# Where finished rows are normalised, and where operand sums are kept, in a Strassen-Winograd down product

## The chip, the core and the metric

One NeuronCore of a Trainium2 chip runs the whole kernel. Its engines each work through a queue of their own, in order: TensorE (PE) multiplies, VectorE (DVE) and ScalarE (ACT) and GpSimd (POOL) work on tiles, and SyncE (SP) issues most of the DMAs; semaphores tie the queues together. The metric is the device time of one execution in microseconds. Three runs of the kernel before had a median of 1727.24 us (1727.08 to 1728.93).

## The reference

2048 tokens of width 1024 pass an attention layer with one head of width 256 and a layer norm, then a gated feed-forward net with 4-bit weights and a second layer norm, all in fp32:

```python
x = _layernorm(x + attention(x))          # q, k, v of width 256, softmax, Wo
Wg, Wu, Wd = dequant(gate), dequant(up), dequant(down)   # 1024x2752, 1024x2752, 2752x1024
h = silu(x @ Wg) * (x @ Wu)               # 2048 x 2752
out = _layernorm(x + h @ Wd)              # (v - mean) / sqrt(var + 1e-5), by rows of 1024
```

The change lies in the last line: in the product `h @ Wd` (the down product) and in the norm of its rows.

## The kernel before, in words

Matmuls keep fp32 accuracy by splitting each operand into a high part and a rest, and by three passes: high times high, high times rest, rest times high (lines 90 to 92). ACT writes the high part of a tile (`c_s<-`, line 1296, or `e_T<-`/`e_B<-`, line 1256), DVE then the rest (lines 1302 and 1261).

The feed-forward products use the Strassen-Winograd scheme: seven products of half-size blocks, P1 to P7, instead of eight. The down product works on 2048 tokens as eight pairs of 128-token tiles, and cuts the 2816 inner rows into 11 runs. It goes over the eight token pairs four times (four visits), so there are 32 pairs in all, numbered 0 to 31 here. A pair of the first visit takes two runs, each later pair three. The results of a pair's products are added into its two row tiles `e_y`, which wait in SBUF through all four visits; after the fourth visit a row tile is complete, and is normalised and stored.

What runs for one pair, engine by engine:

- **PE** (`tensor`, from line 1840) does the products in a cycle: P5, P2, P7 of the pair, P1 and P6 of the next pair, then P4 and P3 of the pair. A product is nine matmuls (six in the first visit). It waits for its split block, for its split weights, and for an accumulator bank. P4 adds into the bank of P7, so it waits until DVE has added P7 into `e_y`.
- **POOL** (`gpsimd_third`) forms the four operand sums of the next pair: s1, s2, s3 (`sums_first`, lines 1313, 1317, 1320; they feed P5, P6, P7) and s4 (`sums_last`, line 1336; it feeds P3). They lie in four tiles `c_sf`, one for each sum, so that a sum of a pair overwrites that of the pair ahead and waits (`before`) until DVE has split that one. A tile holds four runs. In the last visit POOL also adds the kept product P1 into the rows (lines 1522 to 1526), and computes the scale of two finished row tiles (`rstd`, four operations on one column each, lines 560 to 565).
- **ACT** (`scalar`) goes product by product. After product n-1 it makes high parts of weights that fall there, then the high part of the block of product n+3, three products ahead. In the last visit it normalises finished rows (`finish_rows`, line 1617), and there it waits until POOL's scale is there.
- **DVE** (`vector`) goes in the same order: it adds product n-1 into the rows (line 1706), makes the rests of weights and of the block of product n+3, and at two places of a cycle the statistics of a row tile (line 552).
- **SP** (`sync_third`) issues, in one queue, the loads of weights (line 1231), of `h` (line 1201), and the stores of finished rows (line 1459). A store waits until its row is normalised, and what is behind it in the queue waits as well. The rows of pair j-2 are stored at the end of step j.

Weights change only at some pairs. In the last visit pairs 27 and 30 are the first with a new run of weights, so that ACT and DVE split seven new tiles around each of the cycles 26 and 29.

The order is written out by hand in these loops; no planner is at work.

Of the kernel before, what the change touches and what calls it, by code (L numbers as in the profile page):

```python
# [34 lines left out]
HALVES = TOKENS // HALF  # L35
QUAD = KT // 2
# [893 lines left out]
PRODUCTS = HALVES * IN_HALF  # L930
# [3 lines left out]
DEEP, VISITS = 3, 4  # L934
INNER = SLOTS // 2
TOKEN_PAIRS = NKEY // 2
FIRST_PAIR = HALVES * SLOTS
# [15 lines left out]
def product(n):  # L953

    if n >= PRODUCTS:
        i = n - PRODUCTS
        if i < 2:
            return ("P1", "P6")[i], HALVES, FIRST_PAIR
        j, s = (i - 2) // 7, (i - 2) % 7
        if j == PAIRS - 1:  # L960
            return LAST_CYCLE[s], HALVES, FIRST_PAIR + j
        return CYCLE[s], HALVES, FIRST_PAIR + j + (s in (3, 4))
    h, i = n // IN_HALF, n % IN_HALF
    if i in (REST_FIRST, REST_SUM, REST_SECOND, REST_FOURTH):
        return {REST_FIRST: "R1", REST_SUM: "R3", REST_SECOND: "R2", REST_FOURTH: "R4"}[i], h, h * SLOTS + TILES
    if i < 2:
        return ("P1", "P6")[i], h, h * SLOTS
    j, s = (i - 2) // 7, (i - 2) % 7
    return CYCLE[s], h, h * SLOTS + j + (s in (3, 4))


def position(name, h, j):

    if name[0] == "R":
        return h * IN_HALF + {"R1": REST_FIRST, "R3": REST_SUM, "R2": REST_SECOND, "R4": REST_FOURTH}[name]
    if name in ("P1", "P6") and j == 0:
        return h * IN_HALF + (name == "P6")
    s = (LAST_CYCLE if h == HALVES and j == PAIRS - 1 and name not in ("P1", "P6") else CYCLE).index(name)
    return h * IN_HALF + 2 + 7 * (j - (name in ("P1", "P6"))) + s


def block_of(n):

    if n >= PRODUCTS:
        return HALVES * BLOCKS_IN_HALF + n - PRODUCTS
    h, i = n // IN_HALF, n % IN_HALF
    if i == REST_SUM:
        i = REST_FIRST
    elif i == REST_FOURTH:
        i = REST_SECOND  # L990
    return h * BLOCKS_IN_HALF + i - (i > REST_SUM)
# [11 lines left out]
def full(jj):  # L1003

    return jj + 1 - (jj >= TILES) - (jj >= SLOTS + TILES) if jj >= 0 else 0
# [6 lines left out]
def of_pair(jj):  # L1012

    return divmod(jj - FIRST_PAIR, TOKEN_PAIRS)
# [24 lines left out]
def depth(jj):  # L1039

    return len(window(jj - FIRST_PAIR)) if jj >= FIRST_PAIR else QUAD
# [71 lines left out]
class Products:  # L1113
# [163 lines left out]
    def source(self, n):  # L1277

        name, h, jj = product(n)
        a11, a12, a21, a22 = self.blocks(jj)  # L1280
        direct = {"P1": a11, "P2": a12, "P4": a22, "R1": a11, "R2": a12}
        if name in direct:
            return direct[name], None
        k = {"P5": 0, "P6": 1, "P7": 2, "P3": 3}[name]
        return self.sf[k][:, 0:depth(jj), :], k

    def block_hi(self, act, n):
        b, jj = block_of(n), product(n)[2]
# [15 lines left out]

    def sums_first(self, pool, jj):

        base, k = 4 * (full(jj) - 1), depth(jj)
        a11, _, a21, a22 = self.blocks(jj)
        s1, s2, s3 = (self.sf[i][:, 0:k, :] for i in range(3))
        pool.wait_ge(self.wf_in[jj % 2], 16 * weight_loads(jj))  # L1310
        if jj:
            pool.wait_ge(self.slo_done, self.before("P5", jj))
        pool.tensor_tensor(out=s1, in0=a21, in1=a22, op=ALU.add).then_inc(self.s_step, 1)  # L1313
        pool.wait_ge(self.s_step, base + 1)
        if jj:
            pool.wait_ge(self.slo_done, self.before("P6", jj))
        pool.tensor_tensor(out=s2, in0=s1, in1=a11, op=ALU.subtract).then_inc(self.s_step, 1)
        if jj:
            pool.wait_ge(self.slo_done, self.before("P7", jj))
        pool.tensor_tensor(out=s3, in0=a11, in1=a21, op=ALU.subtract).then_inc(self.s_step, 1)  # L1320

    @staticmethod
    def before(name, jj):

        if jj > FIRST_PAIR:
            return block_of(position(name, HALVES, jj - 1 - FIRST_PAIR)) + 1
        h, j = jj // SLOTS, jj % SLOTS
        return block_of(position(name, h, j - 1) if j else position(name, h - 1, TILES - 1)) + 1

    def sums_last(self, pool, jj):  # L1330

        k = depth(jj)
        pool.wait_ge(self.s_step, 4 * (full(jj) - 1) + 2)
        if jj:
            pool.wait_ge(self.slo_done, self.before("P3", jj))
        pool.tensor_tensor(out=self.sf[3][:, 0:k, :], in0=self.blocks(jj)[1], in1=self.sf[1][:, 0:k, :],
                           op=ALU.subtract).then_inc(self.s_step, 1)

    def place(self, tc):
# [210 lines left out]
    def scalar(self, act):  # L1550
        ps = self.ps
        for n in range(ALL):
            name, h, jj = product(n - 1) if n else (None, 0, 0)
            s, bank = jj % 2, 3 * (jj % 2)
            if name:
                act.wait_ge(self.ready, n)
            if name == "P1" and h == HALVES:
                if of_pair(jj)[0] == 0:
                    tp = of_pair(jj)[1]

                    act.wait_ge(self.c12_done, FIRST_PAIR - 2 if tp < 2 else FIRST_PAIR)
                    act.wait_ge(self.c22_done, full(FIRST_PAIR - 3 if tp < 2 else FIRST_PAIR - 1))
                    act.wait_ge(self.c21_done, full(FIRST_PAIR - 3 if tp < 2 else FIRST_PAIR - 1))
                    act.activation(self.p1[tp][:, :], ps[:, bank, :], ACT.Copy).then_inc(self.p1s_done, 1)
            elif name in ("P1", "R1"):
                if jj >= 2:
                    if is_rest(jj - 2):
                        act.wait_ge(self.c12_done, jj - 1)
                    else:
                        act.wait_ge(self.c21_done, full(jj - 2))  # L1570
                act.activation(self.p1s[s][:, :], ps[:, bank, :], ACT.Copy).then_inc(self.p1s_done, 1)
            elif name == "P2" and h < HALVES:
                if jj >= 2:
                    act.wait_ge(self.h0_done, jj - 1)
                    if is_rest(jj - 2):
                        act.wait_ge(self.h1_done, jj - 1)
                act.activation(self.g0[s][:, :], ps[:, bank, :], ACT.Silu).then_inc(self.g0_done, 1)
            elif name == "R2":
                act.wait_ge(self.h0_done, jj - 1)
                act.activation(self.g0[s][0:REST, :], ps[REST:P, bank, :], ACT.Silu).then_inc(self.g0_done, 1)  # L1580
            if n < PRODUCTS:
                for tc in turns_at(n):
                    self.tokens_hi(act, tc)
            for r, operand in splits_at(n):
                self.third_hi(act, r, operand)
            if makes_block(n + 3):
                self.block_hi(act, n + 3)
            if 2 <= n <= PRODUCTS + 1:
                name, _, jj = product(n - 2)
                s = jj % 2  # L1590
                if name == "P3":
                    act.wait_ge(self.c12_done, jj + 1)
                    act.activation(self.c12[s][:, :], self.c12[s][:, :], ACT.Silu).then_inc(self.s12_done, 1)
                elif name == "R4":
                    act.wait_ge(self.c12_done, jj + 1)
                    act.wait_ge(self.h0_done, jj + 1)
                    act.activation(self.g0[s][0:REST, :], self.c12[s][REST:P, :], ACT.Silu).then_inc(self.s12_done, 1)
            if 1 <= n <= TT:
                self.attn.normalise(CHUNKS - 1, n - 1)
            if n > PRODUCTS and product(n - 1)[0] in ("P5", "P7"):  # L1600

                jj = product(n - 1)[2] - 2
                if jj >= FIRST_PAIR and of_pair(jj)[0] == VISITS - 1:
                    self.finish_rows(act, 2 * of_pair(jj)[1] + (product(n - 1)[0] == "P7"))
        for t in LAST_ROWS[0:3]:
            self.finish_rows(act, t)
        t = LAST_ROWS[3]
        act.wait_ge(self.rstd_done, row_order(t))
        act.activation(self.y[t][:, 0:BANK], self.y[t][:, 0:BANK], ACT.Identity, scale=self.rstd[:, t:t + 1],
                       bias=self.neg_mean[:, t:t + 1]).then_inc(self.last_normed[0], 1)  # L1610
        act.wait_ge(self.last_normed[0], 1)
        act.dma_start(self.d["out"].rearrange("(n p) h -> n p h", p=P)[t][:, 0:BANK], self.y[t][:, 0:BANK]
                      ).then_inc(self.stored, 16)
# [360 lines left out]
```

## Time and profile before

| | |
|---|---|
| Median of three runs | 1727.24 us |
| Profiled execution: its own time, its span | 1731.59 us, 1729.8 us |
| PE busy in the span | 1671.5 us (97%) |
| DVE busy | 1311.4 us (76%) |
| POOL busy | 840.7 us (49%) |
| ACT busy | 600.5 us (35%) |
| Chain that ended last | PE 75%, DVE 8%, DMA 6%, POOL 6%, issue 3% |

PE's share is a mean over stages. In the page's row of 40 slices PE stands at 9 tenths or 8 nearly everywhere, and DVE falls and rises between 4 and 9. So the down product has to be read by itself: it fills the span from 1280.6 us to its end, its first visit up to about 1364 us and its last visit from about 1595 us. A cycle of seven products with nine matmuls takes PE 14.36 us where nothing holds it up. Cycle 27 means here the seven products that begin with P5 of pair 27.

### The profile page before, as it was taken

To read this page: it belongs to the slowest core of one execution; us is meant where nothing else is said; L and a number is where in the kernel's file an instruction comes from. 1 tells how busy PE (TensorE), PEld (TensorE's weight loads), DVE (VectorE), ACT (ScalarE), POOL (GpSimd) and SP (SyncE) were. 2 spreads that over 40 slices of the span, in tenths; PEclk is the share of its full clock that TensorE was granted. 3 is DMA by queue.
4 is the path that set the end of the run, shared out by engine and by line. 5 is a ranking of instruction groups with operands and counts; after the bars stand their busy time and mean duration, and the time that the engine had idled before them with its cause. 6 is when DMAs were issued, how large, how long until landed. Compare 5 with 4: busy or idle time off the path is not lost.

```text
span 1729.8 us, 22011 instructions
## 1 busy us (share of the span) xinstructions
PE 1671.5 (97%) x7680; PEld 1378.8 (80%) x7680; DVE 1311.4 (76%) x1758; ACT 600.5 (35%) x1022; POOL 840.7 (49%) x815
## 2 busy tenths in 40 slices
PE   8999899989999999999999999999999999999986
PEld 7888677767888888877888888888878888888764
DVE  7666787775878887545679888988779777778987
ACT  4223242333533333223443323333245333333343
POOL 4233534573456654543236665776623332224665
PEclk9999999999999999999999999999999999999999
DMA  6666545756435654345434555555576333333333
GB/s 212 223 200 207 201 164 195 263 214 246 168 130 174 196 199 132 146 171 183 148 138 173 186 192 192 201 181 174 181 257 228 112 98 115 99 98 122 122 128 140
DMA packets 111886, 298.72 MB, mean 173 GB/s; under 512 B 11509, under 2 KB 35281, under 8 KB 105376
## 3 DMA queue, kind: packets, MB, share of 16 engines
q1 hardware_dynamic: 84816, 198.34, 33.1%
q0 software_dynamic: 26384, 95.57, 16.5%
q10 hardware_dynamic: 576, 3.41, 0.6%
q8 instruction: 62, 1.02, 0.2%
q14 instruction: 48, 0.39, 0.1%
HBM read 202.04 MB, written 95.50 MB: 172 GB/s over the span
## 4 chain that ended last, share of the span: by engine, by line
PE 75%; DVE 8%; DMA 6%; POOL 6%; issue 3%; ACT 1%; SPq 0%; POOLq 0%; DVEq 0%; ACTq 0%
PE ps L90 25%; PE ps L91 25%; PE ps L92 25%; DMA d_sz<-table_up,idx_in 1%; DMA c_xe<-x_scratch 1%; PE ps L1350 1%; POOL b_x L699 1%; DVE c_s L1302 1%; DVE b_stats L552 1%; DMA xe_scratch<-b_xe 1%; DVE b_pt_lo L785 1%; DMA d_sz<-table_gate,idx_in 1%; DVE d_val L158 1%; DMA xe_scratch<-c_xe 1%; DMA b_x<-x 1%
## 5 line engine op out<-in xcount | busy, mean ns | idle before, releaser
L1296 ACT ACTIVATE c_s<-c_sf 128x512 fp32r<-128x512 f32 (+2 forms) x296 | 168.8, 571 | 361.1 <-PE ps L92 274.4
L1302 DVE TENSOR_TENSOR c_s<-c_sf,c_s 128x512 fp32r<-128x512 f32 (+2 forms) x296 | 226.7, 766 | 85.6 <-ACT c_s L1296 81.2
L90 PE MATMUL ps<-c_T,c_s 128*128 128x512 f32 x680 | 266.7, 392 | 5.1 <-DVE c_s L1302 5.1
L91 PE MATMUL ps<-c_T,c_s 128*128 128x512 f32 x680 | 265.6, 391 | 0.0
L92 PE MATMUL ps<-c_T,c_s 128*128 128x512 f32 x680 | 265.4, 390 | 0.0
L90 PE MATMUL ps<-c_B,c_s 128*128 128x512 f32 x528 | 207.2, 392 | 0.0
L92 PE MATMUL ps<-c_B,c_s 128*128 128x512 f32 x528 | 206.4, 391 | 0.0
L91 PE MATMUL ps<-c_B,c_s 128*128 128x512 f32 x528 | 206.3, 391 | 0.0
L1706 DVE TENSOR_TENSOR e_y<-ps,e_y 128x512 f32<-128x512 f32 x192 | 131.1, 683 | 50.4 <-PE ps L92 49.9
L1302 DVE TENSOR_TENSOR c_s<-c_wf,c_s 128x512 fp32r<-128x512 f32 x130 | 121.4, 934 | 51.8 <-ACT c_s L1296 50.8
L90 PEld LDWEIGHTS ps<-c_T,c_s 128*128 128x128 f32 x680 | 128.1, 188 | 32.8 <-DVE c_s L1302 6.0
L92 PEld LDWEIGHTS ps<-c_T,c_s 128*128 128x128 f32 x680 | 128.0, 188 | 27.0
L91 PEld LDWEIGHTS ps<-c_T,c_s 128*128 128x128 f32 x680 | 128.1, 188 | 26.6
L90 PE MATMUL ps<-e_T,c_s 128*128 128x512 f32 x352 | 138.5, 393 | 9.5 <-DVE e_y L1706 8.8
L1296 ACT ACTIVATE c_s<-c_wf 128x512 fp32r<-128x512 f32 x130 | 81.9, 630 | 162.0 <-PE ps L92 144.4
L92 PE MATMUL ps<-e_T,c_s 128*128 128x512 f32 x352 | 137.8, 392 | 0.0
L91 PE MATMUL ps<-e_T,c_s 128*128 128x512 f32 x352 | 137.7, 391 | 0.0
L1313 POOL TENSOR_TENSOR c_sf<-c_wf 128x512 f32<-128x512 f32 x42 | 63.4, 1509 | 115.6 <-DMA c_wf<-w_in 89.8
L158 DVE TENSOR_TENSOR d_val<-d_q,d_sz 128x896 f32<-128x896 uint8 (+2 forms) x70 | 105.5, 1511 | 15.9 <-DMA d_sz<-table_gate,idx_in 6.8
L92 PEld LDWEIGHTS ps<-c_B,c_s 128*128 128x128 f32 x528 | 99.0, 187 | 21.9
L91 PEld LDWEIGHTS ps<-c_B,c_s 128*128 128x128 f32 x528 | 99.1, 188 | 21.2
L90 PEld LDWEIGHTS ps<-c_B,c_s 128*128 128x128 f32 x528 | 99.1, 188 | 21.1
(191 smaller groups left out, 3731.0 us busy)
## 6 DMA issues: line engine op xcount, KB each, us to landing
c_wf<-w_in SPq DMA_DIRECT2D x42, 1024.0 KB, 7.1
hs<-c_h SPq DMA_DIRECT2D x88, 256.0 KB, 2.8
w_in<-d_val POOLq DMA_DIRECT2D x48, 448.0 KB, 6.5
c_hf<-hs SPq DMA_DIRECT2D x19, 768.0 KB, 4.8
a_x_f<-xT SPq DMA_DIRECT2D x32, 256.0 KB, 6.7
b_x<-x SPq DMA_DIRECT2D x16, 512.0 KB, 8.0
x_scratch<-b_x SPq DMA_DIRECT2D x16, 512.0 KB, 3.2
c_xs<-xe_scratch SPq DMA_DIRECT2D x8, 1024.0 KB, 6.2
```

Of the source, the lines that this page charges most:

```text
L90: pe.matmul(out, lhs[0], rhs[0], start=first, stop=False, skip_group_check=chained)
L91: pe.matmul(out, lhs[0], rhs[1], start=False, stop=False, skip_group_check=chained)
L92: return pe.matmul(out, lhs[1], rhs[0], start=False, stop=last, skip_group_check=chained)
L158: dve.tensor_tensor(out=self.val[u % 3][0:rows, 0:width], in0=self.q[u % 2].bitcast(U8)[0:rows, 0:width], in1=self.sz[u % 2].bitcast(U8)[0 ...
L552: ins = dve.bn_stats(stats[:, h, :], x[:, h * BANK:(h + 1) * BANK])
L699: pool.tensor_tensor(out=x[:, t, :], in0=x[:, t, :], in1=self.bo[:, :], op=ALU.add).then_inc(self.bo_added, 1)
L785: dve.tensor_tensor(self.pt_lo[:, k % 4, :], ps[:, self.pt_bank(k), :], self.pt_hi[:, k % 4, :].bitcast(F32), ALU.subtract).then_inc(self. ...
L1296: act.activation(self.s_hl[b % 4][:, 0, 0:depth(jj), :], src, ACT.Copy).then_inc(self.shi_done, 1)
L1302: dve.tensor_tensor(self.s_hl[b % 4][:, 1, 0:k, :], src, self.s_hl[b % 4][:, 0, 0:k, :].bitcast(F32), ALU.subtract).then_inc(self.slo_done, 1)
L1313: pool.tensor_tensor(out=s1, in0=a21, in1=a22, op=ALU.add).then_inc(self.s_step, 1)
L1350: tr = pe.transpose(self.ps[:, turn_bank(tc), t * P:(t + 1) * P], self.xs[n % ROWS_RING][:, t, i * P:(i + 1) * P], self.keep["ident"][:, :])
L1706: dve.tensor_tensor(y, ps[:, bank, :], y, ALU.add).then_inc(done, 1)
```

## The change

Two edits. The first sets where ACT normalises finished rows. Before, the two row tiles of pair j-2 are normalised in cycle j behind P5 and behind P7. Now they are normalised behind P6 (which is of pair j+1) and behind P4, which is four products later for the first and three for the second. In the last cycle, which has only five products, the places stay behind P5 and P7.

The second sets where POOL's sums of the first visit lie. There a pair uses two of the four runs of a `c_sf` tile. Now pairs 1, 3, 5 and 7 use the upper half of each tile and the even pairs the lower half, so that a sum of pairs 2 to 7 waits for the split of the pair two ahead of it (`jj - 2`), and no longer for that of the pair just ahead. Pair 1 waits for what pair 0 waits for. From the second visit on nothing of this changes.

```diff
-        return self.sf[k][:, 0:depth(jj), :], k
+        return self.sum_place(k, jj), k
+
+    def sum_place(self, k, jj):
+
+        at = QUAD // 2 * (FIRST_PAIR < jj < FIRST_PAIR + TOKEN_PAIRS and jj % 2 != FIRST_PAIR % 2)
+        return self.sf[k][:, at:at + depth(jj), :]
...
-        s1, s2, s3 = (self.sf[i][:, 0:k, :] for i in range(3))
+        s1, s2, s3 = (self.sum_place(i, jj) for i in range(3))
...
     def before(name, jj):
 
+
+        if FIRST_PAIR + 1 < jj < FIRST_PAIR + TOKEN_PAIRS:
+            return block_of(position(name, HALVES, jj - 2 - FIRST_PAIR)) + 1
+        if jj == FIRST_PAIR + 1:
+            jj -= 1
         if jj > FIRST_PAIR:
...
-        pool.tensor_tensor(out=self.sf[3][:, 0:k, :], in0=self.blocks(jj)[1], in1=self.sf[1][:, 0:k, :],
+        pool.tensor_tensor(out=self.sum_place(3, jj), in0=self.blocks(jj)[1], in1=self.sum_place(1, jj),
                            op=ALU.subtract).then_inc(self.s_step, 1)
...
-            if n > PRODUCTS and product(n - 1)[0] in ("P5", "P7"):
-
-                jj = product(n - 1)[2] - 2
-                if jj >= FIRST_PAIR and of_pair(jj)[0] == VISITS - 1:
-                    self.finish_rows(act, 2 * of_pair(jj)[1] + (product(n - 1)[0] == "P7"))
+            if n > PRODUCTS:
+
+                name, _, jj = product(n - 1)
+                j = jj - FIRST_PAIR - (name == "P6")
+                even, odd = ("P5", "P7") if j == PAIRS - 1 else ("P6", "P4")
+                if name in (even, odd) and j - 2 >= PAIRS - TOKEN_PAIRS:
+                    self.finish_rows(act, 2 * of_pair(FIRST_PAIR + j - 2)[1] + (name == odd))
```

In ACT's queue this is, in cycle 28 before, from the block of P6 of pair 29 (`c_sf_118`) on. `c_s` are the split blocks, `c_hf` the loaded tiles of `h`, `e_y_168` and `e_y_169` the two row tiles of pair 26; the `c_hf_121` row directly behind the first `e_y` is the block of P4 of pair 28.

```order
L1296 ACTIVATE c_s_111<-c_sf_118 128x384
L1617 ACTIVATE e_y_168<-e_y_168,e_neg_mean,e_rstd 128x1024
L1296 ACTIVATE c_s_112<-c_hf_121 128x384
L1296 ACTIVATE c_s_113<-c_sf_120 128x384
L1617 ACTIVATE e_y_169<-e_y_169,e_neg_mean,e_rstd 128x1024
L1296 ACTIVATE c_s_114<-c_sf_117 128x384
L1296 ACTIVATE c_s_111<-c_hf_122 128x384
L1296 ACTIVATE c_s_112<-c_sf_119 128x384
L1256 ACTIVATE e_B_154<-e_B_154 128x512
```

And the same stretch of ACT's queue now; `e_B_154` is the weight tile B11, whose high part is made for the first time for P1 of pair 30.

```order
L1301 ACTIVATE c_s_111<-c_sf_118 128x384
L1301 ACTIVATE c_s_112<-c_hf_121 128x384
L1301 ACTIVATE c_s_113<-c_sf_120 128x384
L1301 ACTIVATE c_s_114<-c_sf_117 128x384
L1301 ACTIVATE c_s_111<-c_hf_122 128x384
L1628 ACTIVATE e_y_168<-e_y_168,e_neg_mean,e_rstd 128x1024
L1301 ACTIVATE c_s_112<-c_sf_119 128x384
L1628 ACTIVATE e_y_169<-e_y_169,e_neg_mean,e_rstd 128x1024
L1256 ACTIVATE e_B_154<-e_B_154 128x512
```

Both `e_y` rows moved down, past four blocks and past three; the blocks kept their order, and the second `e_y` row now stands directly ahead of `e_B_154`. The queues of PE, DVE, POOL and SP hold the same instructions in the same order as before.

## Rows read from the trace of the kernel before

**Rows 1.** Busy time by stretch, cycles 25 to 30: stretch, length, engines, clock, DMA.

```profile
1609.64:1624.00 14.36, 14.36 (x64) 11.82 (x63) 12.37 (x21) 3.68 (x7) 9.75 (x9) 1.00 0.29 91
1624.00:1638.36 14.36, 14.36 (x64) 11.82 (x63) 12.95 (x18) 8.35 (x14) 10.27 (x14) 1.00 0.49 168
1638.36:1656.22 17.86, 15.23 (x64) 11.60 (x63) 16.30 (x27) 6.73 (x12) 11.04 (x16) 1.00 0.41 137
1656.22:1672.40 16.18, 14.62 (x64) 11.74 (x63) 12.77 (x22) 5.61 (x9) 12.10 (x16) 1.00 0.32 113
1672.40:1688.60 16.20, 14.51 (x64) 11.64 (x63) 13.97 (x20) 7.36 (x13) 12.12 (x16) 1.00 0.53 173
1688.60:1707.10 18.50, 15.29 (x65) 11.71 (x64) 16.93 (x28) 7.39 (x13) 11.69 (x16) 1.00 0.30 115
```

**Rows 2.** Waits, 1590 to 1730: us in total, times, longest.

```profile
PE ps L90 <- DVE e_y L1706: 6.7, 5, 1.7
PE ps L90 <- DVE c_s L1302: 3.0, 4, 1.4
...
ACT c_s L1296 <- POOL c_sf L1317: 18.1, 6, 4.8
ACT e_y L1617 <- POOL e_neg_mean L565: 15.6, 8, 2.8
...
DVE c_s L1302 <- ACT c_s L1296: 7.0, 5, 2.4
DVE e_T L1261 <- ACT e_T L1256: 2.9, 2, 1.5
```

**Rows 3.** Timeline of PE, cycle 28: start, duration, idle before, releaser.

```profile
1668.22 0.47 PE L90 MATMUL ps<-e_T,c_s 128*128 128x512 f32 x1 [1.56 <-DVE e_y L1706]
```

**Rows 4.** Timeline of ACT, cycle 28.

```profile
1661.18 0.53 ACT L1296 ACTIVATE c_s<-c_sf 128x384 fp32r<-128x384 f32 x1 [4.15 <-POOL c_sf L1317]
1663.83 1.24 ACT L1617 ACTIVATE e_y<-e_y,e_neg_mean,e_rstd 128x1024 f32<-128x1024 f32 x1 [2.12 <-POOL e_neg_mean L565]
1664.97 0.51 ACT L1296 ACTIVATE c_s<-c_hf 128x384 fp32r<-128x384 f32 x1
```

**Rows 5.** Timeline of DVE, cycle 28.

```profile
1661.74 0.75 DVE L1302 TENSOR_TENSOR c_s<-c_sf,c_s 128x384 fp32r<-128x384 f32 x1 [0.92 <-ACT c_s L1296]
1662.41 0.68 DVE L1706 TENSOR_TENSOR e_y<-ps,e_y 128x512 f32<-128x512 f32 x1
1665.51 0.56 DVE L1302 TENSOR_TENSOR c_s<-c_hf,c_s 128x384 fp32r<-128x384 f32 x1 [2.42 <-ACT c_s L1296]
...
1667.43 0.65 DVE L1706 TENSOR_TENSOR e_y<-ps,e_y 128x512 f32<-128x512 f32 x1
```

**Rows 6.** Timeline of SP's queue behind cycle 28.

```profile
1667.03 0.98 SPq L1459 DMA_DIRECT2D out<-e_y  x2
1668.11 1.10 SPq L1231 DMA_DIRECT2D e_B<-wa  x1
```

**Rows 7.** Instructions on tile e_B, 1590 to 1730: its loads.

```profile
DMA to landing us min/median/max: 2.5/3.0/6.3
```

**Rows 8.** DMA issues, 1590 to 1730: queue, count, KB, median us to landing.

```profile
e_B<-wa SPq DMA_DIRECT2D x2, 256.0 KB, 4.5
```

**Rows 9.** Timeline of POOL, pairs 28 and 29.

```profile
1653.11 1.01 POOL L1336 TENSOR_TENSOR c_sf<-c_hf,c_sf 128x384 f32<-128x384 f32 x1 [4.67 <-DVE c_s L1302]
...
1659.88 1.22 POOL L1317 TENSOR_TENSOR c_sf<-c_sf,c_hf 128x384 f32<-128x384 f32 x1
```

**Rows 10.** Timelines of PE, DVE and POOL at the first visit's start.

```profile
1288.27 0.47 PE L90 MATMUL ps<-e_T,c_s 128*128 128x512 f32 x1 [2.10 <-DVE e_y L1706]
...
1286.36 1.17 DVE L1633 TENSOR_TENSOR c_h<-c_g,c_c 64x512 f32<-64x512 f32 x1
...
1281.70 1.06 POOL L1313 TENSOR_TENSOR c_sf<-c_hf 128x256 f32<-128x256 f32 x1 [7.55 <-DVE c_s L1302]
```

**Rows 11.** Busy time of PE by stretch there: length, busy, clock, DMA.

```profile
1288.00:1292.00 4.00, 3.73 (x10) 0.61 0.92 273
1296.00:1300.00 4.00, 4.00 (x20) 1.00 1.05 400
```

**Rows 12.** Instructions on tile c_sf, 1590 to 1730: ns min/median/max.

```profile
L1302 DVE TENSOR_TENSOR c_s<-c_sf,c_s x31: 540/755/1700, 1590.6 to 1711.4; 128x384 fp32r<-128x384 f32 x31
```

More of the change, by code:

```diff
@@ L1305, in sums_first @@
     def sums_first(self, pool, jj):
-        base, k = 4 * (full(jj) - 1), depth(jj)
+        base = 4 * (full(jj) - 1)
         a11, _, a21, a22 = self.blocks(jj)
-        s1, s2, s3 = (self.sf[i][:, 0:k, :] for i in range(3))
+        s1, s2, s3 = (self.sum_place(i, jj) for i in range(3))
         pool.wait_ge(self.wf_in[jj % 2], 16 * weight_loads(jj))
@@ L1330, in sums_last @@
     def sums_last(self, pool, jj):
-        k = depth(jj)
         pool.wait_ge(self.s_step, 4 * (full(jj) - 1) + 2)
```

## The prediction

> **What bounds the kernel now.** I read the busy time by stretch first, then the list of waits, then one cycle in the timelines, engine by engine.
>
> The stretches [rows 1] are cycles of the down product. In cycles 25 and 26 PE is busy for all of the 14.36 us. From cycle 27 on a cycle takes 17.86, 16.18, 16.20 and 18.50 us, 68.74 together, for the same matmuls; four cycles at PE's own pace would be 57.44. So 11.3 us are lost there, and the clock stands at 1.00 in each of these rows, so it isn't the clock. In the first visit PE waits once, 2.10 us at 1288 [rows 10]. Nowhere else in the down product is there anything that this change could give back.
>
> The list of waits [rows 2] gives PE's nine stalls: five behind DVE's adds (6.7 us), four behind DVE's splits (3.0). DVE in turn waited for ACT (7.0 and 2.9), and ACT for POOL, in two places: for the sum s2 (18.1) and, at the normalising, for the scale (15.6).
>
> Cycle 28 shows how these hang together. s2 of pair 29 is done at 1659.88 + 1.22 = 1661.10 [rows 9], and ACT makes its block at 1661.18. Next in ACT's queue stands the first row tile of pair 26: it waits 2.12 us for POOL, starts at 1663.83, and only at 1664.97 does the block of P4 follow [rows 4]. DVE, in its own order, needs this block before it may add P7. It waits 2.42 us, splits at 1665.51, does a row's statistics, and adds P7 at 1667.43 [rows 5]. P4 accumulates onto P7's bank and starts at 1668.22, 1.56 us late [rows 3]. The bound is thus a chain POOL, ACT, DVE, PE, and what ACT waits for in it, the scale, is needed by no product.
>
> **The change part by part.** *Normalising later.* Ten activations of 1.24 us move (two for each of the pairs 24 to 28); the two of the last cycle stay. Behind P6 and P4 their scale has been there for some time: in cycle 28 the first would stand behind P6, 4.1 us (two products of 14.36 / 7 = 2.05 us) after the end of P7. ACT itself is busy for 5.6 to 8.4 us of a cycle [rows 1], and its blocks run three products ahead, so 1.24 us there delays no block that is due: price nothing, covered by these 6 us.
>
> What goes is DVE's wait. In cycle 28 the block of P4 would be made right behind that of P6, at some 1661.7, half a microsecond long. DVE's add at 1662.41 is followed by the split at about 1663.0 and no longer at 1665.51. P7 is then added by 1664.9 + 0.65 = 1665.6, and PE would want P4 at 1668.22 - 1.56 = 1666.66. That stall is gone with 1.1 us to spare.
>
> What is late next is DVE itself. Its busy time by cycle is 16.30, 12.77, 13.97, 16.93 [rows 1]: over PE's 14.36 in cycles 27 and 30, where it also splits the seven new weight tiles. I take the larger of the two for each cycle: 16.30 + 14.36 + 14.36 + 16.93 = 61.95 against 68.74, a gain of 6.8 us. The upper end is that DVE's work flows over from one cycle into the next: then it is only the sum of DVE, 59.97, a gain of 8.8, and with cycle 26 counted in (12.95 + 59.97 = 72.92 against 83.10) 10.2. The lower end is below.
>
> *SP's queue.* The stores of finished rows wait for the normalising, and the next loads of weights stand behind them. This counts once, behind cycle 28, where B11 for P1 of pair 30 follows the two stores [rows 6]. It was issued 1668.11 - 1656.22 = 11.9 us after the cycle began. Now the second row tile is normalised behind P4, which ends 6 x 2.05 = 12.3 us into the cycle; a block (0.5), the activation (1.24) and a store's issue (half of 0.98) make it 14.6. The load lands after 2.5 to 6.3 us [rows 7], 4.5 in the median of the two loads of this kind [rows 8]: at 17.1, 19.1 or 20.9. Then follow the tile's high part, its rest and the block's rest, some 0.6 us each by splits of like shape [rows 4, 5, 12]: ready at 18.9, 20.9 or 22.7. P1 is due at 14.36 + 3 x 2.05 = 20.5. So it is late by 0, 0.4 or 2.2 us. A stall of 2.10 us was followed by a stretch at 0.61 of the clock, so near the level of 1.2 GHz for most of it, and ten matmuls in 4 us where later twenty ran [rows 10, 11]; that is another 4 x 0.39 = 1.6. Ends: nothing and 3.8. I take 0.6, near the median, with a little for DVE's work that has piled up meanwhile. The loads behind cycles 26 and 29 have slack: their tiles are split only in the cycle that follows.
>
> *Sums of the first visit.* POOL stood 7.55 us before s1 of pair 1, waiting for a DVE split and not for the load [rows 10]; these sums can now run sooner. But PE doesn't wait for sums there. Its one stall follows DVE's add of P6. Just ahead of that add DVE took 1.17 us for a product of 64x512, where an add of twice the rows takes 0.68 [rows 5, 10], and POOL was at its sums in that time. If POOL has finished by then, 0.5 us go, and with a stall of 1.6 the clock may stay up (1.6 more): a gain of 2.1. If POOL's sums meet DVE's splits a few microseconds sooner, 0.5 is lost. I take 0, the row that it is nearest to being PE's, which has no wait but this one. From pair 2 on POOL's freedom is hidden behind PE, which doesn't wait in the visit's rest; without that cover it would cost nothing either, as sums only come earlier.
>
> Sum: 6.8 - 0.6 + 0 = 6.2 us. The profiled execution took 1731.59, so 1725.4 for such a one; it stands 4.35 above the median of the runs. From that median, 1727.24 - 6.2 = 1721.0 us.
>
> **The rivals.** *DVE's work flows over.* For: DVE works three products ahead where it can, and cycles 26, 28 and 29 have 0.4 to 1.6 us to spare, so that 27 and 30 need not take their full 16.30 and 16.93. Against: DVE can't add what PE hasn't done, and P4 leaves it only two products. Then the gain is 8.8, up to 10.2: 1718.4, down to 1717.0.
>
> *Stores hold up the weights.* For: B11 is already late in its cycle, and it goes later. Against: by then the `h` loads that shared the DMA engines with it have landed. With the landing at 6.3 us and the clock down the gain is 6.8 - 3.8 = 3.0: 1724.2.
>
> *DVE and POOL get into each other's way (slower).* The splits of `c_sf` took from 540 to 1700 ns for one shape [rows 12]: short where POOL stands, long where it works. POOL is busy 11.0 to 12.1 us of a cycle now [rows 1]; the cycles get shorter, its work doesn't. The place is DVE's 28 block splits of cycles 27 to 30. If each took 0.31 us more, DVE's 59.97 would be 68.74 again and the gain nil; from there on it is a loss. If they rose by 0.45 each (12.6 us) the time would be 59.97 + 12.6 - 68.74 = 3.8 longer: 1731.0. Against: what POOL does first in a cycle, s4, waits for DVE's split of P3, so that the two meet at the same places as before, whatever the cycle's length. By the Trainium skill (SBUF — State Buffer, "Who interferes with whom") a VectorE instruction with both inputs in SBUF and a GpSimd instruction that reads SBUF take turns, and the second to start waits for the whole of the first; the longest and shortest split here agree with that. By this rule a split could wait for a whole sum, which speaks for this rival if the two meet anew.
>
> *No change.* POOL's chain could hold instead: s4, the three adds, s1 and s2 must be done before P6's block, and ACT waited 18.1 us for s2. From s4 to s2's end it is 1653.11 to 1661.10, 8.0 us [rows 9], and s4 may start when P3's block is split, which runs three products ahead. P6 stands eight products behind that, 16.4 us. So it has 8 us of room, and the wait of ACT is one that PE doesn't feel. Then: 1727.2.
>
> **How the numbers follow.** My forecast 55%, the flow over 20%, the stores 14%, slower 6%, no change 5%. What a measurement of this kernel can tell from no change is about 0.2%, 3.45 us: faster means below 1723.8, slower above 1730.7. The forecast and the flow over are faster, and of the stores' case a third: 0.79. Slower 0.06, the rest 0.15. The range reaches from 1714.9 (10.2 and the first visit's 2.1) to 1726.5, just short of no change: 1715 to 1726.5.
>
> **What would show it.** Right: in the changed profile cycles 28 and 29 take 14.4 to 15.5 us and 27 and 30 less than 17; ACT's waits at the normalising (15.6) are nearly nil; PE's remaining stalls in the last visit are behind DVE's splits, in cycles 27 and 30; DVE's wait for ACT shrinks to what the B11 load makes it. The stretch at 1288 to 1292 stays as it is. Wrong: cycles that keep 16 us with DVE busy all through (contention), a stall of 2 us or more at P1 of pair 30 with ACT waiting for the load (the stores), or a stall at P6 with ACT waiting for s2 (POOL's chain).

## The result and the profile after

The changed kernel takes 1721.99 us in the median of seven runs (1717.85 to 1723.09), the kernel before 1728.09 in seven beside it (1725.95 to 1731.42). The ratio is 0.9956, with a 95% interval of 0.9944 to 0.9968: 6.1 us by the medians, where 6.2 were forecast. The profiled execution of the changed kernel took 1723.09 us (span 1721.3), 8.50 less than that of before.

Where these 8.50 us come from is read first in the busy time by stretch. These are cycles 26 to 30, and they answer to [rows 1] (stretch, length, then busy time and instructions of PE, PEld, DVE, ACT and POOL, then the clock, DMA share, GB/s).

```profile
1622.96:1637.32 14.36, 14.36 (x64) 11.82 (x63) 14.09 (x21) 8.07 (x14) 10.79 (x15) 1.00 0.41 134
1637.32:1652.40 15.08, 14.82 (x65) 11.66 (x64) 15.01 (x24) 7.16 (x12) 11.35 (x15) 1.00 0.48 170
1652.40:1666.76 14.36, 14.36 (x65) 11.81 (x64) 13.38 (x23) 5.84 (x9) 12.80 (x17) 1.00 0.36 129
1666.76:1681.79 15.03, 14.63 (x65) 11.70 (x63) 12.26 (x20) 7.21 (x14) 11.74 (x15) 1.00 0.62 210
1681.79:1698.63 16.84, 15.06 (x65) 11.60 (x63) 16.74 (x28) 7.83 (x12) 12.20 (x16) 1.00 0.28 95
```

Cycles 27 to 30 take 61.31 us together, where they took 68.74: 7.43 us. Cycle 27 begins 1.04 us earlier (1637.32 against 1638.36), which comes from the first visit and is followed up below (the stall there ends 0.43 us later than before, and 1.47 are gained behind it). The rest, from the start of cycle 31 to the end of the span, is 22.67 against 22.70. 7.43 + 1.04 + 0.03 is the whole difference.

The list of waits of the changed kernel, 1590 to 1730, answers to [rows 2] (us in total, times, longest).

```profile
ACT c_s L1301 <- POOL c_sf L1322: 15.8, 5, 4.5
...
ACT e_B L1256 <- DMA e_B<-wa: 4.2, 1, 4.2
...
ACT e_y L1628 <- POOL e_neg_mean L565: 3.4, 3, 1.5
...
DVE e_B L1261 <- ACT e_B L1256: 2.7, 1, 2.7
...
PE ps L90 <- DVE c_s L1307: 2.0, 3, 1.4
...
DVE c_s L1307 <- ACT c_s L1301: 1.3, 2, 0.9
...
PE ps L90 <- DVE e_y L1717: 1.0, 2, 0.6
```

PE's waits fell from 9.7 us in nine to 3.0 in five. ACT's wait for the scale fell from 15.6 to 3.4: 1.20 and 0.65 in the last cycle, whose places the change keeps, and 1.51 behind it, at the rows that are finished last. DVE's wait for ACT's blocks fell from 7.0 to 1.3. ACT's long wait for the sum s2 is still there (15.8), and it costs PE nothing, as before. What is new is a wait of ACT for the load of B11, 4.2 us, and behind it one of DVE, 2.7.

Cycle 28 shows the chain of the prediction cut. The timelines of ACT and DVE there answer to [rows 4, 5]:

```profile
1657.39 0.53 ACT L1301 ACTIVATE c_s<-c_sf 128x384 fp32r<-128x384 f32 x1 [4.18 <-POOL c_sf L1322]
1657.82 0.51 ACT L1301 ACTIVATE c_s<-c_hf 128x384 fp32r<-128x384 f32 x1
...
1663.39 1.23 ACT L1628 ACTIVATE e_y<-e_y,e_neg_mean,e_rstd 128x1024 f32<-128x1024 f32 x1
...
1665.43 1.23 ACT L1628 ACTIVATE e_y<-e_y,e_neg_mean,e_rstd 128x1024 f32<-128x1024 f32 x1
```

```profile
1659.22 0.54 DVE L1307 TENSOR_TENSOR c_s<-c_hf,c_s 128x384 fp32r<-128x384 f32 x1
...
1661.12 0.65 DVE L1717 TENSOR_TENSOR e_y<-ps,e_y 128x512 f32<-128x512 f32 x1
```

The block of P4 now follows that of P6 with no gap (1657.39, 1657.82). DVE splits it at 1659.22 without a wait, where it had waited 2.42 us, and adds P7 by 1661.77. That is 9.4 us into the cycle; PE wants P4 at five products, 10.3 us. P4 has no stall. The two normalising activations find their scale ready: neither row carries a wait.

PE's remaining stalls in the last visit, from its timeline; they answer to [rows 3]:

```profile
1641.89 0.50 PE L90 MATMUL ps<-e_T,c_s 128*128 128x512 f32 x1 [0.26 <-DVE c_s L1307]
...
1677.62 0.47 PE L90 MATMUL ps<-e_T,c_s 128*128 128x512 f32 x1 [0.40 <-DVE e_y L1717]
...
1685.40 0.50 PE L90 MATMUL ps<-e_B,c_s 128*128 128x512 f32 x1 [1.41 <-DVE c_s L1307]
...
1688.11 0.50 PE L90 MATMUL ps<-e_T,c_s 128*128 128x512 f32 x1 [0.37 <-DVE c_s L1307]
...
1705.61 0.47 PE L90 MATMUL ps<-e_T,c_s 128*128 128x512 f32 x1 [0.62 <-DVE e_y L1717]
```

Three are behind DVE's splits, in cycles 27 and 30, as forecast. One is at P4 of cycle 29, behind an add, which the forecast did not have. The idle time is less than what a cycle loses: the 0.40 of cycle 29 go with 0.67 over PE's pace (15.03 against 14.36). The one in the last cycle was there before too.

The stall in cycle 29 hangs on SP's queue. Its timeline answers to [rows 6]; ACT's and DVE's rows of B11 follow.

```profile
1664.64 2.39 SPq L1468 DMA_DIRECT2D out<-e_y  x2
1667.14 0.38 SPq L1231 DMA_DIRECT2D e_B<-wa  x1
```

```profile
1670.88 0.63 ACT L1256 ACTIVATE e_B<-e_B 128x512 fp32r<-128x512 f32 x1 [4.22 <-DMA e_B<-wa]
```

```profile
1671.55 0.72 DVE L1261 TENSOR_TENSOR e_B<-e_B 128x512 fp32r<-128x512 f32 x1 [2.74 <-ACT e_B L1256]
1672.19 0.55 DVE L1307 TENSOR_TENSOR c_s<-c_hf,c_s 128x384 fp32r<-128x384 f32 x1
```

The load is issued 14.74 us into cycle 28 (1667.14 - 1652.40), 14.6 were worked out. It is there 3.74 us later. The block of P1 is split at 1672.74, and P1 is due at 1666.76 + 3 x 2.05 = 1672.91: just in time. But DVE has stood idle for 2.74 us, its work is late, and P4 of this cycle waits 0.40 for it.

In the first visit the stretch behind the one stall now reads as follows: PE's stall, the busy time of PE by stretch, and the rows of POOL and DVE that answer to [rows 10, 11]; the first of DVE's lies 10 us ahead of the other.

```profile
1288.70 0.47 PE L90 MATMUL ps<-e_T,c_s 128*128 128x512 f32 x1 [1.85 <-DVE e_y L1717]
```

```profile
1288.00:1292.00 4.00, 3.30 (x14) 1.00 0.77 240
```

```profile
1276.96 0.74 POOL L1318 TENSOR_TENSOR c_sf<-c_hf 128x256 f32<-128x256 f32 x1 [2.38 <-DMA c_hf<-hs]
```

```profile
1277.17 1.61 DVE L1261 TENSOR_TENSOR e_B<-e_B 128x1024 fp32r<-128x1024 f32 x1
...
1287.27 0.68 DVE L1644 TENSOR_TENSOR c_h<-c_g,c_c 64x512 f32<-64x512 f32 x1
```

POOL's sum s1 runs at 1276.96 and no longer at 1281.70, and it now waits for its load. DVE's product of 64x512 takes 0.68 us and no longer 1.17, but a split of a weight tile ahead of it takes 1.61 beside POOL's sums, where it took 1.21. The stall is 1.85 us, a quarter of a microsecond shorter. And the clock stays at 1.00 behind it (in the stretch from 1292 to 1296 too), where it stood at 0.61 before. From the stall's end to cycle 27 are 348.62 us here (1637.32 - 1288.70) and were 350.09: 1.47 us, of which the stall's quarter is no part.

### The profile page after: what moved, and what is told of

It reads as the page before. It is cut to its first block, busy times and chain, and to the rows that moved or that the text cites. A ratio compares the mean times of both kernels' runs of the same rounds, so it can differ in the third digit from the quotient of the medians.

```text
span 1721.3 us, 22011 instructions
## 1 busy us (share of the span) xinstructions
PE 1671.1 (97%) x7680; PEld 1379.2 (80%) x7680; DVE 1310.7 (76%) x1758; ACT 600.8 (35%) x1022; POOL 841.5 (49%) x815
## 4 chain that ended last, share of the span: by engine, by line
PE 76%; DVE 10%; DMA 6%; POOL 4%; issue 3%; ACT 1%; SPq 0%; DVEq 0%; POOLq 0%; ACTq 0%
PE ps L90 25%; PE ps L91 25%; PE ps L92 25%; DMA d_sz<-table_up,idx_in 2%; DVE c_s L1307 1%; DMA c_xe<-x_scratch 1%; PE ps L1359 1%; DMA xe_scratch<-b_xe 1%; DVE b_stats L552 1%; DVE b_pt_lo L785 1%; DVE d_val L158 1%; DMA xe_scratch<-c_xe 1%; DVE d_val L166 1%; DVE e_y L1717 1%; DVE b_neg_max L804 1%
## 5 line engine op out<-in xcount | busy, mean ns | idle before, releaser
L1345 POOL TENSOR_TENSOR c_sf<-c_wf,c_sf 128x512 f32<-128x512 f32 x42 | 55.5, 1323 | 124.4 <-DVE c_s L1307 124.4
```

The source lines that it names most:

```text
L1345: pool.tensor_tensor(out=self.sum_place(3, jj), in0=self.blocks(jj)[1], in1=self.sum_place(1, jj), op=ALU.subtract).then_inc(self.s_step, 1)
```

## The experiments

The cycles of all runs stand in one table, each from the start of one P5 to the next in PE's timeline. The last two columns are PE's one stall at the start of the first visit and the time from its end to cycle 27.

| Kernel | 27 | 28 | 29 | 30 | Sum | Stall, at | To cycle 27 |
|---|---|---|---|---|---|---|---|
| before | 17.86 | 16.18 | 16.20 | 18.50 | 68.74 | 2.10, 1288.27 | 350.09 |
| changed | 15.08 | 14.36 | 15.03 | 16.84 | 61.31 | 1.85, 1288.70 | 348.62 |
| normalising only | 15.04 | 14.36 | 15.04 | 16.82 | 61.26 | 2.10, 1284.16 | 348.22 |
| sums only | 17.86 | 16.20 | 16.40 | 18.40 | 68.86 | 1.85, 1283.52 | 349.78 |
| stores behind loads | 15.09 | 14.36 | 14.36 | 15.91 | 59.72 | 1.66, 1289.01 | 348.58 |
| normalised a cycle later | 15.05 | 14.36 | 14.36 | 16.20 | 59.97 | 1.83, 1290.13 | 348.56 |
| POOL's adds small | 14.36 | 14.36 | 15.08 | 14.70 | 58.50 | 1.85, 1287.00 | 349.66 |
| normalising, stores behind | 15.09 | 14.36 | 14.36 | 15.92 | 59.73 | 2.10, 1286.56 | 349.80 |
| changed, again | 15.06 | 14.37 | 15.80 | 16.81 | 62.04 | 1.85, 1287.84 | 349.78 |

The first four experiments ran on one chip beside 17 runs of the kernel before (median 1729.16), the last three on another beside 11 (1731.35).

**Each edit by itself.** The first kernel takes the changed kernel and sets the sums back as they were:

```diff
-        return self.sum_place(k, jj), k
+        return self.sf[k][:, 0:depth(jj), :], k
...
-        if FIRST_PAIR + 1 < jj < FIRST_PAIR + TOKEN_PAIRS:
-            return block_of(position(name, HALVES, jj - 2 - FIRST_PAIR)) + 1
-        if jj == FIRST_PAIR + 1:
-            jj -= 1
...
```

> Only the place of the normalising is changed; the sums of the first visit lie as before. My theory (ACT's wait for the scale was the cost in the last visit, and the first visit's gain belongs to the sums): cycles 27 to 30 take the 61.3 us of the changed kernel (before 68.7), the stall at P7 of pair 0 is 2.1 us again with the clock down behind it, and the time lies 1.6 us over the changed kernel, ratio to before 0.9965 to 0.997. Rival (the clock behind that stall falls or stays up by chance of the execution): same time as the changed kernel, 0.9956, and the clock may stay up.

Measured: 1720.41 us (1718.12 to 1721.93, 6 runs), ratio 0.9949 (0.9934 to 0.9965). The cycles are those of the changed kernel. The second kernel sets the normalising back and keeps the sums:

```diff
-                even, odd = ("P5", "P7") if j == PAIRS - 1 else ("P6", "P4")
-                if name in (even, odd) and j - 2 >= PAIRS - TOKEN_PAIRS:
-                    self.finish_rows(act, 2 * of_pair(FIRST_PAIR + j - 2)[1] + (name == odd))
+                jj = product(n - 1)[2] - 2
+                if jj >= FIRST_PAIR and of_pair(jj)[0] == VISITS - 1:
+                    self.finish_rows(act, 2 * of_pair(jj)[1] + (product(n - 1)[0] == "P7"))
```

> Only the sums of the first visit are changed; rows are normalised where they were. My theory: cycles 27 to 30 take 68.7 us as before, the stall at P7 of pair 0 is 1.85 us, the clock stays at 1.00 behind it, and the time is 1.6 us under before, ratio 0.999. Rival (clock by chance): 0.2 us under before, which can't be told from none. A third, that the sums carry part of the last visit's gain: cycles 27 to 30 under 67.

Measured: 1728.13 us (1725.0 to 1732.11, 12 runs), ratio 0.9995 (0.9985 to 1.0006). So the whole gain is the first edit's, and the second is worth nothing that the whole time can show. What it does shows only at the stall: 2.10 us in all three profiles with these sums as before, 1.66 to 1.85 in all six with them moved.

The clock behind the stall, in PE's timeline and its busy time by stretch, first with the sums as before, then with the sums alone:

```profile
1284.16 0.47 PE L90 MATMUL ps<-e_T,c_s 128*128 128x512 f32 x1 [2.10 <-DVE e_y L1708]
```

```profile
1284.00:1288.00 4.00, 3.84 (x17) 1.00 0.95 277
```

```profile
1283.52 0.61 PE L90 MATMUL ps<-e_T,c_s 128*128 128x512 f32 x1 [1.85 <-DVE e_y L1715]
```

```profile
1284.00:1288.00 4.00, 4.00 (x13) 0.61 1.01 307
```

After the longer stall of 2.10 us the clock stayed at 1.00, after the shorter one of 1.85 it went to 0.61. That is the reverse of what the pair before and changed seemed to show. So the clock's fall isn't the sums' doing. That the changed kernel's profile gained 1.47 us between the stall and cycle 27 was chance of that execution, and what I expected of the first kernel from it (some 1.6 us more than the changed one) was wrong.

**The stores out of the way of the loads.** The changed kernel, with the stores of a pair issued behind the next step's first four weight loads and no longer ahead of them:

```diff
+            if visit == VISITS - 1 and tp >= 3:
+                for t in (2 * tp - 6, 2 * tp - 5):
+                    store(t)
             operands(j, ("T1", "B21"))
...
-            if visit == VISITS - 1 and tp >= 2:
-                for t in (2 * tp - 4, 2 * tp - 3):
-                    store(t)
+        for t in (NKEY - 6, NKEY - 5):
+            store(t)
```

> The changed kernel, but SP issues the stores of a pair's rows behind the weight loads of the next step (B11, T2, T4, B22), no longer ahead of them. My theory (the load of B11 behind the stores leaves DVE 2.7 us without work in cycle 28 to 29, which it lacks in cycle 30): ACT's wait of 4.2 us for B11 shrinks to under 1, DVE's 2.7 us go, P4 of pair 29 no longer stalls, cycle 29 takes 14.4 instead of 15.0 and cycle 30 16.0 or less instead of 16.8: 1.2 to 2 us under the changed kernel. Rival (DVE can't use that time, since it has nothing to do ahead of PE): only the 0.6 us of cycle 29 go and cycle 30 stays at 16.8.

Measured: cycles 29 and 30 fall from 15.03 and 16.84 to 14.36 and 15.91, 1.6 us. SP's queue, and the busy time of cycles 29 and 30:

```profile
1661.16 0.33 SPq L1231 DMA_DIRECT2D e_B<-wa  x1
...
1664.93 2.38 SPq L1468 DMA_DIRECT2D out<-e_y  x2
```

```profile
1667.04:1681.40 14.36, 14.36 (x64) 11.82 (x63) 14.29 (x22) 8.17 (x14) 12.25 (x15) 1.00 0.48 161
1681.40:1697.31 15.91, 15.05 (x64) 11.60 (x63) 15.84 (x25) 7.28 (x12) 11.64 (x15) 1.00 0.32 121
```

B11 is issued 8.5 us into cycle 28 and no longer 14.7, and ACT's and DVE's waits for it are gone from the list. DVE does 14.29 us of work in cycle 29, where it did 12.26, and 0.9 less is left for cycle 30. So the late load costs 0.7 in its own cycle and 0.9 in the next. The whole time, 1721.54 us (1719.41 to 1723.24, 6 runs, ratio 0.9955, 0.9939 to 0.997), doesn't show these 1.6 us against the changed kernel's. They are small beside a spread that this change doesn't touch: in the nine profiles the stall at the first visit's start ends anywhere from 1283.5 to 1290.1 us.

**Normalised a whole cycle later.** Behind P5 and P7 as before the change, but for the pair three back, so that the scale has a cycle to come; the stores go a step later too:

```diff
-                even, odd = ("P5", "P7") if j == PAIRS - 1 else ("P6", "P4")
-                if name in (even, odd) and j - 2 >= PAIRS - TOKEN_PAIRS:
-                    self.finish_rows(act, 2 * of_pair(FIRST_PAIR + j - 2)[1] + (name == odd))
+                j, first = jj - FIRST_PAIR, PAIRS - TOKEN_PAIRS
+                if name in ("P5", "P7") and j - 3 >= first:
+                    self.finish_rows(act, 2 * (j - 3 - first) + (name == "P7"))
+                elif j == PAIRS - 1 and name in ("P2", "P4"):
+                    self.finish_rows(act, 2 * (j - 2 - first) + (name == "P4"))
```

> The changed kernel, but rows are normalised at the old places, behind P5 and P7, of the pair three back and no longer two back, so that the scale is long there; pair 29 behind P2 and P4 of the last cycle; SP stores one step later. My theory (what cost was the wait for the scale, not the 1.24 us of the activation and not its place): cycles 27 and 28 as in the changed kernel (15.1 and 14.4), and since the stores come early in a cycle, B11 is not held up: 1 to 2 us under the changed kernel. Rival (the activation itself, ahead of the block of P4, delays DVE): cycles 27 and 28 take 0.5 to 1.5 us more each than in the changed kernel, and the time is 1 to 3 us over it.

Measured: the cycles are 59.97 us, and ACT's waits for the scale, 15.6 before, are 0.5. The activations stand where they stood before the change, in front of P4's block, and cycles 28 and 29 run at PE's pace. So it was the wait that cost, not the activation nor its place. B11 is issued 9.7 us into cycle 28, ACT still waits 2.9 for it, but DVE doesn't. Cycle 30 takes 0.3 more than with the stores behind the loads (16.20 against 15.91): DVE got 0.24 less done in cycles 28 and 29 (27.43 against 27.67), and why is left open. Whole: 1722.53 us (1717.58 to 1723.82, 6 runs), ratio 0.9953 (0.9935 to 0.997), again not to be told from the changed kernel's.

**What binds cycles 27 and 30.** The changed kernel, with POOL's three adds of finished products reduced to one column; the rest of those adds is left out, so its time is not that of the whole computation. It ran once.

```diff
-            c22, c21 = (self.y[2 * tp + 1][:, bass.ts(h, BANK)] for h in (1, 0))
-            c12, p1 = self.y[2 * tp][:, BANK:HID], self.p1[tp][:, :]
+            c22, c21 = (self.y[2 * tp + 1][:, BANK * h:BANK * h + 1] for h in (1, 0))
+            c12, p1 = self.y[2 * tp][:, BANK:BANK + 1], self.p1[tp][:, 0:1]
```

> The changed kernel, but POOL's three adds of the kept product P1 into the rows, in the last visit, work on one column of the 512; the rest of that addition is left out. Theory A (DVE is over PE's pace in cycles 27 and 30 because its splits wait behind POOL's adds and sums): DVE's busy time in cycles 27 and 30 falls by 2 us or more (from 16 and 17), the longest split there falls from 1.6 us to 1.1 or less, the stalls at P2 and P7 of pair 30 (1.41 and 0.37) go and cycle 30 takes 15.0 or less instead of 16.8. Theory B (DVE's own work is too much there, with the seven weight tiles): its busy time stays within 0.7 us and cycle 30 stays over 16.2.

First the rows of the changed kernel on which the theory rests, three of POOL and three of DVE in cycles 29 and 30:

```profile
1679.05 1.73 POOL L1531 TENSOR_TENSOR e_y<-e_y,e_p 128x512 f32<-128x512 f32 x1
...
1683.28 1.64 POOL L1535 TENSOR_TENSOR e_y<-e_y,e_p 128x512 f32<-128x512 f32 x1 [0.92 <-DVE e_y L1717]
...
1686.30 1.34 POOL L1322 TENSOR_TENSOR c_sf<-c_sf,c_hf 128x384 f32<-128x384 f32 x1
```

```profile
1679.57 1.64 DVE L1307 TENSOR_TENSOR c_s<-c_sf,c_s 128x384 fp32r<-128x384 f32 x1
...
1683.72 1.62 DVE L1307 TENSOR_TENSOR c_s<-c_hf,c_s 128x384 fp32r<-128x384 f32 x1
...
1686.69 1.37 DVE L1307 TENSOR_TENSOR c_s<-c_sf,c_s 128x384 fp32r<-128x384 f32 x1
```

The first two splits begin half a microsecond into an add of POOL and end 0.4 us behind it (1681.21 against 1680.78, 1685.34 against 1684.92), where the shortest take 0.54 in all. The second one is what P2 of pair 30 waits 1.41 us for. The third stands beside a sum and not an add: it begins 0.39 us into s2 and ends 0.42 behind it (1688.06 against 1687.64), and P7 of pair 30 waits 0.37 for it. The stall of 0.26 in cycle 27 is of that kind too: its split takes 1.37 us from 1640.46 on, beside an s2 of 1.35 from 1640.06 on. With the small adds, the busy time of cycles 27 and 30, and the splits in the tile's rows (ns min/median/max):

```profile
1636.66:1651.02 14.36, 14.36 (x64) 11.82 (x63) 13.92 (x24) 7.28 (x12) 7.69 (x15) 1.00 0.53 178
...
1680.46:1695.16 14.70, 14.70 (x65) 11.67 (x63) 14.63 (x25) 8.67 (x14) 9.06 (x15) 1.00 0.32 109
```

```profile
L1307 DVE TENSOR_TENSOR c_s<-c_sf,c_s x30: 541/555/1372, 1593.0 to 1698.6; 128x384 fp32r<-128x384 f32 x30
L1307 DVE TENSOR_TENSOR c_s<-c_hf,c_s x23: 544/552/987, 1591.0 to 1697.5; 128x384 fp32r<-128x384 f32 x23
```

DVE's busy time falls from 15.01 to 13.92 in cycle 27 and from 16.74 to 14.63 in cycle 30; over cycles 26 to 30 it is 64.40 for 114 instructions, where the changed kernel has 71.48 for 116. PE's stalls behind splits in the last visit are gone. The one stall that is left, 0.48 us in cycle 29, is B11's. The median split of `c_sf` goes from 755 to 555 ns. The meetings with the sums are still there: P7's split in cycle 30 takes 1.37 us again (from 1683.20, beside an s2 from 1682.81 to 1684.16), but it is done at 1684.57, and PE wants P7 at 1680.46 + 2 x 2.05 = 1684.56. So what held PE in cycles 27 and 30 is DVE's splits standing beside POOL's adds; a sum made PE wait where the adds had made DVE late already. Two of my numbers missed: I had expected more off DVE in cycle 27 than the 1.1 us; and no split over 1.1 us, where the longest of `c_sf` still takes 1.37, POOL's sums being still there. The whole time, 1718.75 us, is of a single run.

**The best of both, and the changed kernel again.** The kernel with the normalising moved, the stores behind the loads and the sums of the first visit as before (the diffs of the first and third experiments together):

> The normalising moved as in the changed kernel, the stores behind the next weight loads, and the first visit's sums as before the change. My theory (the sums' edit is worth nothing, the stores' place 1.6 us): cycles 27 to 30 as with the stores behind the loads (15.1, 14.4, 14.4, 15.9), ratio to before 0.9945 to 0.9955, 1 to 2 us under the changed kernel run beside it. Rival (the sums' edit is worth its 1.6 us after all): ratio 0.996 or over, level with the changed kernel.

Measured: 1719.78 us (1718.15 to 1723.19, 6 runs), ratio 0.9938 (0.992 to 0.9956), and the cycles of the third experiment to 0.01 us. Its ratio is a little under what I expected. Beside it the changed kernel once more:

> The changed kernel itself, beside the others of this call. My theory: ratio 0.9955 to 0.9965, 1 to 2 us over the kernel with the stores behind the loads; the clock behind the stall at P7 of pair 0 may fall or stay up, and cycles 27 to 30 are the same whichever it does (15.1, 14.4, 15.0, 16.8). Rival (the stores' place gives nothing in the whole): level with it.

Measured: 1723.06 us (1718.2 to 1725.72, 6 runs), ratio 0.9949 (0.993 to 0.9968), under what I expected here too. Its cycles were to be the same, and in cycle 29 they aren't: 15.80 and not 15.03. ACT's timeline shows why.

```profile
1671.93 0.63 ACT L1256 ACTIVATE e_B<-e_B 128x512 fp32r<-128x512 f32 x1 [4.99 <-DMA e_B<-wa]
```

The load took 4.5 us here from its issue at 1667.42, and P1 of pair 30 stalled 0.43 and P4 0.45. So how late B11 is varies with the landing, and by these two profiles it costs 1.6 to 2.3 us in cycles 27 to 30. With the stores behind the loads this is gone, and the kernel is 3.3 us under the changed one by the medians of these runs, where I had expected 1 to 2; as the intervals overlap, only the cycles (59.73 against 61.31 and 62.04) show it for sure.

## Why the prediction held, and where it didn't

The time was forecast at 1721.0 and came to 1721.99, inside the range. Its terms didn't all have the size that I gave them, and that the sum came so near is in part luck.

- **The chain POOL, ACT, DVE, PE.** As predicted, and shown from three sides: with the edit alone (61.26), without it (68.86), and with the activations in their old place and the scale in time (59.97). Cycle 28 was to take 14.4 to 15.5 us and takes 14.36; cycle 29 likewise, 15.03; 27 and 30 were to be under 17 and are. P7 was to be added with 1.1 us to spare; it is done 0.9 ahead.
- **DVE's share, the larger of PE and DVE cycle by cycle (61.95).** Mis-sized by 2.2 us. The step that failed is that I took DVE's busy time of each cycle from the kernel before and left it in its cycle. Where B11 doesn't disturb, the four cycles are 59.72 and 59.73, a gain of 9.0. That is the rival in which DVE's work flows over (8.8), which I had at 20%, and my argument against it failed: DVE can't add what PE hasn't done, but it can split ahead. In cycle 26 it now does 14.09 us of work, where it did 12.95, and cycle 27 is left with 15.01 of 16.30. That DVE waited for ACT in cycle 26 too was hidden there, since PE didn't stall. That 59.72 lies so close to the plain sum of 59.97 is chance, as DVE no longer does 59.97 in these cycles: with the stores behind the loads it is busy for 15.02, 13.38, 14.29 and 15.84, 58.53 in all, so 27 and 30 go at DVE's pace and 28 and 29 at PE's. The rival's upper end (10.2, cycle 26 counted in) wasn't reached: cycles 26 to 30 are 74.08 there, between DVE's sum of 72.92 and the 76.31 (14.36 + 61.95) of each cycle's larger.
- **The stores and B11 (0.6).** Right in place and kind: the issue at 14.7 for 14.6, the landing between the ends, DVE's work piled up. Mis-sized: 1.6 us in the one profile, 2.3 in the other, where I took 0.6. I counted P1's lateness, of which the first profile has none, and little of DVE's idle time: cycle 30 is full and can't make up for all of its 2.74 us. Of the 1.6 us, 0.9 is found in cycle 30.
- **The two misses have opposite signs**: 2.2 too little gain and 1.0 to 1.7 too little loss. The forecast of 6.2 for the cycles and the 7.4 and 6.7 measured in two profiles lie so near each other for that reason, which is luck. So is 6.1 against 6.2 in the whole time: the same kernel, run again, was 8.3 us under the kernel before by the medians (1723.06 against 1731.35), and the two intervals overlap.
- **The sums of the first visit (0).** Right as a sum: 0.9995. The detail was half right. The product of 64x512 did get 0.5 us shorter, and other DVE work got longer; 0.25 of gain was left at the stall in the one profile, up to 0.44 in the others. The clock, which I had tied to the stall's length, doesn't follow it, and "the stretch at 1288 to 1292 stays as it is" was wrong for this profile.
- **DVE and POOL in each other's way.** It didn't get worse: the splits of `c_sf` have the same 540 and 755 ns, and 1695 for 1700. But I had it only as a thing that the change might add to. By the small adds it is what still binds cycles 27 and 30. Of the no change rival nothing is seen: ACT waits 15.8 us for s2, and no product is late behind it.

What stays open: what cycle 30 would gain if POOL's sums were out of the way too; with the adds small it is 0.34 over PE's pace. The small adds also free POOL itself, but of the waits in the list only DVE's 1.3 us for ACT could hang on POOL's pace; PE's 2.0 us all stand behind splits that lasted 1.37 us or more. And the 1.6 to 2.3 us between the changed kernel and the best one show in the cycles, but not in the whole time, with the first 1280 us in it.

## What to carry to other kernels

An operation that nothing needs soon shouldn't stand in an engine's queue ahead of one that a product needs, if its own input comes late; look what it waits for, not how long it takes. When such an operation is moved, follow the DMA that it releases into its queue, and see which load stands behind it: nothing here waited for the stores, but DVE waited for a weight load behind them. Where an engine works ahead of PE over several cycles, its work doesn't stay in the cycle where the trace before has it. Size what is left by its sum over the full stretch, with the cycle ahead that has room, beside the sum of each cycle's larger, and look for the time between them (72.92, 74.08 and 76.31 here).

## What the runs showed of the hardware

The same stall is followed by a fallen clock in one execution and not in the next. In nine profiles PE stood 1.66 to 2.10 us at the start of the first visit; the clock fell behind it in three (0.61 and 0.61 behind 2.10 and 1.85, and 0.57 in the second profile of the changed kernel, behind 1.85; that is near the level of 1.2 GHz for most of such a stretch of 4 us), and stayed at 1.00 in six, among them two at 2.10. From the stall to cycle 27 the three took 349.8 to 350.1 us, four of the others 348.2 to 348.6 (the remaining two, 349.7 and 349.8, have a second stall behind the first, of 0.76 and 0.59 us). So by these differences a fall costs 1.2 to 1.9 us (the changed kernel's own two profiles, with the same stall and no other between, differ by 1.16), and I should have given it a chance of its own rather than tie it to the stall's length. The Trainium skill (TensorE: Matmul & The Clock Gate, Part 1) says that the hardware's watch on PE's activity runs free of the kernel's own start, so that the moment of a change of clock varies. That one and the same stall was followed by a fall or by none fits this; what decides between them no run here shows.

How long a DVE split lasts, both of whose inputs lie in SBUF, depends here on what POOL does: 0.54 us at the shortest, 1.62 and 1.64 when it begins into an add of POOL, 1.37 into a sum, with its end 0.42 or 0.43 us behind the end of POOL's instruction each time. The Trainium skill (SBUF — State Buffer, "Who interferes with whom") says that of the two the later waits for the whole of the earlier; the rows agree to about 0.1 us (an end 0.42 behind where a whole split takes 0.54), and so do the medians that fell with the small adds. DVE's add of a product, with one input in PSUM, kept its time beside POOL: 0.68 us at 1685.27, all of it within POOL's sum s1 (1684.89 to 1686.22). What surprised me was the size of it for PE: all of the 2.0 us that PE still waits for splits stand behind splits that met POOL, 1.41 behind a single one.
